# A four-layer graph network on one core: a2 squared in the second layer and copied sixteen times in DRAM, with the copies of adj and a2 issued during the recurrence

## The diff under test

adj squared is now also computed on GpSimd in the second layer's block, pair by pair, and stored to a2_rows there. The copies of adj into e_rows move from the first layer's block to the recurrence's block; behind them every 16-row piece of a2_rows is copied sixteen times into a2_copies. The recurrence's block waits for all of these. The main loop's a2 load then has 16 as its outermost dimension, so that 8 partitions each read one copy. The preparation of the last layer still squares adj for its product, but no longer stores it.

```diff
--- before.py
+++ after.py
@@ -26,6 +26,7 @@
 PAIR_ROWS = 2 * ROWS
 PPG = P // PAIR_ROWS
 SPREAD = 8
+COPIES = 16
 HPAIRS = PPG // 2
 
 
@@ -47,6 +48,7 @@
     coeff = float(np.float32(-0.5) / (width * width))
 
     e_rows = nc.dram_tensor("e_rows_dram", (B, PPG, 2 * SPREAD, ROWS * P), F32).ap()
+    a2_copies = nc.dram_tensor("a2_copies_dram", (B, PPG, COPIES, PAIR_ROWS * P), F32).ap()
     a2_rows = nc.dram_tensor("a2_rows_dram", (B, P, P), F32).ap()
     rf_parts = parts.rearrange("t b j f -> (t b) j f").rearrange("(b t) j f -> b t j f", t=3)
 
@@ -66,6 +68,8 @@
         col = sb("col", [P, 10])
         row = sb("row", [P, 6, P])
         staged = sem("adj_staged")
+        copied = sem("a2_copied")
+        a2_out = [sem(f"a2_out{u}") for u in range(2)]
         pick = sb("pick", [P, P], BF16)
         b_gate = sb("b_gate", [P, 2])
         deg = sb("deg", [P, 2, B])
@@ -229,15 +233,6 @@
                 cx.enter_context(nc.semaphore("l0_" + n))
                 for n in ("ah_ok", "xs_ok", "s_ok", "st_ok", "o_ok", "t_ok", "r_ok"))
 
-            @block.sync
-            def _(sp):
-
-                for b in range(B):
-                    rows = adjt[b].rearrange("(s r) i -> s (r i)", r=ROWS)
-                    sp.dma_start(e_rows[b].rearrange("s (h k) c -> (s h) k c", h=2),
-                                 rows.unsqueeze(1).to_broadcast([2 * PPG, SPREAD, ROWS * P])).then_inc(staged, 16)
-
-
             @block.gpsimd
             def _(pool):
                 def body(g, u, live):
@@ -319,15 +314,21 @@
             def ps(name):
                 return cx.enter_context(nc.psum_tensor("l1_" + name, [P, 2, 512], F32))
 
-            x1, x1t, gt = (tmp(n, [P, 2, 2 * P]) for n in ("x1", "x1t", "gt"))
+            x1, x1t, gt, a2 = (tmp(n, [P, 2, 2 * P]) for n in ("x1", "x1t", "gt", "a2"))
             proj = tmp("proj", [P, 2, 2, 3 * P])
 
             ps_t, ps_p = ps("ps_t"), ps("ps_p")
             ps_a = cx.enter_context(nc.psum_tensor("l1_ps_a", [P, 2, 2, 512], F32))
-            n_ok, cp_ok, g_ok, t_ok, xt_ok, p_ok, pj_ok, a_ok, ev_ok = (
+            n_ok, cp_ok, g_ok, t_ok, xt_ok, p_ok, pj_ok, a_ok, ev_ok, sq_ok = (
                 cx.enter_context(nc.semaphore("l1_" + n))
-                for n in ("n_ok", "cp_ok", "g_ok", "t_ok", "xt_ok", "p_ok", "pj_ok", "a_ok", "ev_ok"))
-
+                for n in ("n_ok", "cp_ok", "g_ok", "t_ok", "xt_ok", "p_ok", "pj_ok", "a_ok", "ev_ok", "sq_ok"))
+
+            @block.sync
+            def _(sp):
+                for g in range(PAIRS):
+                    sp.wait_ge(sq_ok, g + 1)
+                    sp.dma_start(a2_rows[2 * g:2 * g + 2].rearrange("b j f -> j b f"),
+                                 apart(a2[:, g % 2, :])).then_inc(a2_out[g % 2], 16)
 
             @block.gpsimd
             def _(pool):
@@ -338,6 +339,9 @@
                     pool.wait_ge(n_ok, g + 1)
                     nc.gpsimd.tensor_tensor(apart(gt[:, u, :]), apart(duo(adj_t, g)), twice(wt[:, OFFD, :]), ALU.mult).then_inc(g_ok, 1)
                     nc.gpsimd.tensor_copy(duo(x_all, g), x1[:, u, :]).then_inc(cp_ok, 1)
+                    if g >= 2:
+                        pool.wait_ge(a2_out[u], 16 * (g // 2))
+                    nc.gpsimd.tensor_tensor(a2[:, u, :], duo(adj_t, g), duo(adj_t, g), ALU.mult).then_inc(sq_ok, 1)
                 run_steps(pool, PAIRS, 0, body)
 
             @block.vector
@@ -428,6 +432,17 @@
 
             @block.sync
             def _(sp):
+                for b in range(B):
+                    rows = adjt[b].rearrange("(s r) i -> s (r i)", r=ROWS)
+                    sp.dma_start(e_rows[b].rearrange("s (h k) c -> (s h) k c", h=2),
+                                 rows.unsqueeze(1).to_broadcast([2 * PPG, SPREAD, ROWS * P])).then_inc(staged, 16)
+                for u in range(2):
+                    sp.wait_ge(a2_out[u], 16 * (PAIRS // 2))
+                for b in range(0, B, 2):
+                    rows = a2_rows[b:b + 2].rearrange("b (s r) i -> (b s) (r i)", r=PAIR_ROWS)
+                    sp.dma_start(a2_copies[b:b + 2].rearrange("b s k c -> (b s) k c"),
+                                 rows.unsqueeze(1).to_broadcast([2 * PPG, COPIES, PAIR_ROWS * P])).then_inc(copied, 16)
+                sp.wait_ge(copied, 16 * (B // 2))
                 sp.wait_ge(staged, 16 * B)
 
             @block.vector
@@ -693,7 +708,6 @@
                 cx.enter_context(nc.semaphore("l3p_" + n))
                 for n in ("n_ok", "cp_ok", "sq_ok", "hi_ok", "rest_ok", "mid_ok", "lo_ok", "t_ok", "xt_ok", "f_ok", "rfs_ok", "q_ok", "y_ok"))
             rf_out = [cx.enter_context(nc.semaphore(f"l3p_rf_out{u}")) for u in range(RING)]
-            a2_out = [cx.enter_context(nc.semaphore(f"l3p_a2_out{u}")) for u in range(RING)]
 
             def graphs2(t, b):
                 return (t[b:b + 2] if isinstance(b, int) else t[bass.ds(b, 2)]).rearrange("b j f -> j b f")
@@ -704,9 +718,6 @@
                 def body(g, u, live):
                     b = 2 * g if isinstance(g, int) else sp.snap(2 * g)
                     b3 = 2 * g - 6 if isinstance(g, int) else sp.snap(2 * g - 6)
-                    if live(0):
-                        sp.wait_ge(sq_ok, g + 1)
-                        sp.dma_start(graphs2(a2_rows, b), apart(a2[:, u, :])).then_inc(a2_out[u], 16)
                     if live(3):
                         j, v = g - 3, (u - 3) % RING
                         sp.wait_ge(lo_ok, j + 1)
@@ -714,7 +725,6 @@
                             sp.dma_start(graphs2(rf_parts[:, part], b3), apart(cut[:, v, part, :])).then_inc(rf_out[v], 16)
                 run_steps(sp, PAIRS, 3, body, RING)
                 for u in range(RING):
-                    sp.wait_ge(a2_out[u], 16 * ((PAIRS + RING - 1 - u) // RING))
                     sp.wait_ge(rf_out[u], 48 * ((PAIRS + RING - 1 - u) // RING))
 
             @block.gpsimd
@@ -726,7 +736,6 @@
                         pool.wait_ge(n_ok, g + 1)
                         if is_later(g, RING):
                             pool.wait_ge(q_ok, g - RING + 1)
-                            pool.wait_ge(a2_out[u], g * 4 - u * 4)
                         nc.gpsimd.tensor_tensor(a2[:, u, :], duo(adj_t, g), duo(adj_t, g), ALU.mult).then_inc(sq_ok, 1)
                         nc.gpsimd.tensor_copy(duo(x_all, g), x3[:, u % 2, :]).then_inc(cp_ok, 1)
                     if live(3):
@@ -873,9 +882,8 @@
                         sp.wait_ge(ha_ok, 2 * (r - AB) + 2)
                     if s % HPAIRS == 0:
                         load_rf(b, s // HPAIRS, taken[s // HPAIRS])
-                    src = rows_of(a2_rows, b)[s * PAIR_ROWS:(s + 1) * PAIR_ROWS]
-                    sp.dma_start(a2[:, s % AB, :].rearrange("p (j i) -> p j i", i=P),
-                                 src.partition_broadcast(P)).then_inc(a2_in[s % AB], 16)
+                    src = a2_copies[b, s].unsqueeze(1).to_broadcast([COPIES, P // COPIES, PAIR_ROWS * P])
+                    sp.dma_start(a2[:, s % AB, :], src).then_inc(a2_in[s % AB], 16)
 
                 for r in range(LEAD):
                     load_adj(r)
```

## What the kernel has to compute

```python
def _L3_gnn_ref(r, e, A, W1, b1, W2, b2, Wa, Wd1, bd1, Wd2, bd2):   # called with e = A = adj
    g = jnp.exp(coeff * (e[:, :, :, None] - offsets) ** 2)           # 64 Gaussians per edge
    h = ssp(jnp.einsum('bijg,fg->bijf', g, W1) + b1)
    Wf = jnp.einsum('bijf,gf->bijg', h, W2) + b2
    rf = jnp.einsum('bjd,fd->bjf', r, Wa)
    Wf = Wf * A[:, :, :, None]
    y = jnp.einsum('bjf,bijf->bif', rf, Wf * A[:, :, :, None])       # A enters squared: a2
    y = ssp(jnp.einsum('bif,df->bid', y, Wd1) + bd1)
    return jnp.einsum('bid,ed->bie', y, Wd2) + bd2

x = _layernorm(x + _L0_gnn_ref(x, adj, ...), axis=-1)   # graph convolution
x = _layernorm(x + _L1_gnn_ref(x, adj, ...), axis=-1)   # gated recurrence over 128 nodes
x = _layernorm(x + _L2_gnn_ref(x, adj, ...), axis=-1)   # graph convolution
x = _layernorm(x + _L3_gnn_ref(x, adj, adj, ...), axis=-1)
```

## Where the time went without the edit

| | |
|---|---|
| median of 3 runs | 4070.47 us (4034.64 to 4085.75) |
| profiled execution, its own time | 4038.24 us |
| span of the profile | 4036.5 us |
| PE busy | 3710.8 us (92%) |
| ACT busy | 3122.7 us (77%) |
| DVE busy | 2865.0 us (71%) |
| POOL busy | 155.7 us (4%) |
| DMA traffic | 874.26 MB, mean 217 GB/s |
| median time to landing, a2 load / e_rows load into `big` | 19.3 / 21.1 us |
| first load of the main loop issued | 752.11 us after the start |

### Its profile

The page is one execution under the profiler, slowest core; times in us unless marked ns, Lnnn a source line. Parts: engine busy times, 40 slices in busy tenths (PEclk is TensorE's granted clock), DMA queues, the critical chain, the costliest instruction groups (busy, mean ns, idle before and its releaser), DMA issues. The chain is left out here.

```text
span 4036.5 us, 68279 instructions
## 1 busy us (share of the span) xinstructions
PE 3710.8 (92%) x26528; PEld 2819.3 (70%) x26528; DVE 2865.0 (71%) x3740; ACT 3122.7 (77%) x3801; POOL 155.7 (4%) x261
## 2 busy tenths in 40 slices
PE   6688886699999999999999999999999999999996
PEld 6577765566677777777777767777767776777774
DVE  4235569676777777777777777777777777777778
ACT  3245554688889888899899888989889888888883
POOL 2110006300000000000000000000000000000000
PEclk9899989899999999999999999999999999999998
DMA  9400001899998989988888998889999999999892
GB/s 296 137 1 1 1 1 43 204 248 245 252 255 265 252 254 256 262 265 263 264 267 261 248 243 256 262 265 255 243 252 264 241 255 242 260 254 254 262 247 68
DMA packets 208862, 874.26 MB, mean 217 GB/s; under 512 B 45344, under 2 KB 61856, under 8 KB 142880
## 3 DMA queue, kind: packets, MB, share of 16 engines
q1 hardware_dynamic: 207952, 868.30, 79.0%
q10 hardware_dynamic: 592, 1.58, 0.1%
HBM read 855.12 MB, written 48.23 MB: 224 GB/s over the span
## 5 line engine op out<-in xcount | busy, mean ns | idle before, releaser
L924 PEld LDWEIGHTS l_ps_y<-big 128*128 128x128 f32 x16384 | 1871.0, 192 | 182.4 <-issue 182.4
L924 PE MATMUL l_ps_y<-big 128*128 128x128 f32 x16384 | 1968.7, 278 | 0.6 <-DVE big L995 0.6
L995 DVE SCALAR_TENSOR_TENSOR big<-big,adj_t 128x1024 f32<-128x1024 f32 x1024 | 1249.2, 1220 | 599.1 <-DMA adj_t<-a_rows_dram 382.4
L963 ACT ACTIVATE big<-l_ps_v,col 128x1024 f32<-128x1024 f32 x1024 | 1086.8, 1113 | 403.4 <-PE l_ps_v L899 400.4
L984 DVE TENSOR_TENSOR big<-l_ps_rf,wt 128x1024 f32<-128x1024 f32 x1024 | 1249.2, 1220 | 194.5 <-PE l_ps_rf L912 192.1
L899 PE MATMUL l_ps_v<-big,w 64*128 64x512 f32 x2344 | 552.9, 591 | 16.6 <-ACT big L954 16.4
L912 PE MATMUL l_ps_rf<-big,pick 64*128 64x512 bf16 x2048 | 395.9, 383 | 90.0 <-DMA big<-adj_parts_dram 43.2
L899 PE MATMUL l_ps_v<-l_gauss_more,w 64*128 64x512 f32 x1752 | 411.7, 589 | 0.0
L912 PEld LDWEIGHTS l_ps_rf<-big,pick 64*128 64x128 bf16 x2048 | 100.4, 93 | 445.2 <-DVE big L984 250.1
L899 PEld LDWEIGHTS l_ps_v<-big,w 64*128 64x128 f32 x2344 | 226.0, 189 | 165.3 <-issue 140.5
L950 ACT ACTIVATE big<-big,col 128x1024 f32<-128x1024 f32 x293 | 324.3, 1147 | 12.1 <-DMA big<-e_rows_dram 12.1
(11 more groups left out here) (119 smaller groups left out, 2324.3 us busy)
## 6 DMA issues: line engine op xcount, KB each, us to landing
adj_t<-a_rows_dram SPq DMA_DIRECT2D x512, 1024.0 KB, 19.3
big<-e_rows_dram SPq DMA_DIRECT2D x293, 512.0 KB, 21.1
l_gauss_more<-e_rows_dram SPq DMA_DIRECT2D x219, 512.0 KB, 20.8
e_rows_dram<-in_adjt_dram SPq DMA_DIRECT2D x64, 512.0 KB, 18.4
adj_parts_dram<-l3p_cut SPq DMA_DIRECT2D x96, 64.0 KB, 1.8
big<-adj_parts_dram SPq DMA_DIRECT2D x256, 24.0 KB
a_rows_dram<-big SPq DMA_DIRECT2D x32, 128.0 KB, 2.0
out_dram<-x_all SPq DMA_DIRECT2D x16, 256.0 KB, 2.4
```

The source lines that it names most:

```text
L924: last = nc.tensor.matmul(ps_y[:, 0:P], ws[:, w, c], ha[:, w, c], start=s == 0 and u == 0 and j == 0, stop=s == PPG - 1 and u == 1 and j = ...
L963: nc.scalar.activation(ha[:, (2 * r + u) % WS, :], ps_v[:, u, :], ACT.Softplus, bias=col[:, C_B1:C_B1 + 1]).then_inc(sp_ok, 1)
L995: nc.vector.scalar_tensor_tensor(dst, dst, -LN2, sides, ALU.add, ALU.mult).then_inc(ha_ok, 1)
```

## Expected

DMA was taken to keep the main loop from TensorE's floor. First layer -38, recurrence +33 and main loop -130 sum to -135 us, giving 3,930 us, range 3,865 to 4,070.

## Measured

The edit cost 8.0% of the run time.

| | before | after |
|---|---|---|
| median | 4055.31 us (4034.64 to 4085.75, 4 runs) | 4379.09 us (4377.24 to 4387.14, 4 runs) |
| span of the profile | 4036.5 us | 4375.4 us |
| start of the recurrence's first operation | 293.93 us | 256.65 us |
| first operation behind the recurrence's block | 571.79 us | 575.43 us |
| main loop: first load issued | 752.11 us | 755.06 us |

The ratio is 1.0796 with a 95% interval of 1.0715 to 1.0876: the kernel became 8% slower. Of the 339 us between the two spans, 336 lie in the main loop (3,219.8 us before, 3,555.8 after; 6.29 and 6.94 us a step) and 3 ahead of it. Some kernels here also have slower executions, and a ratio is taken over the fast ones alone, so it can differ from that of the two medians beside it.

What follows compares the result with a forecast made beforehand.

Steps and rivals of the forecast that it cites:

- The term of -130 us: Main loop: separate a2 copies lift the DMA rate past the need, returning two thirds or more of 165 us.
- The floor: Main loop: TensorE's own pace, 6.02 us a step or 3,082 us, 165 us less than now; DMA keeps it from there.
- First layer and recurrence: Before the main loop: moving e_rows copies gains 38 us; copies taking 306 us outlast the recurrence's arithmetic by 30 to 35.
- The rival: Writing into tiles limits, loop unchanged; a2 copies end 95 us or more after the recurrence: 4,160 us; chance 0.07 slower by over 2%.

## Review

### Why the prediction was wrong

**The cause of the loss.** The changed kernel took 4379.09 us against 4055.31 because its a2 load has a source pattern with 16 outermost and 8 repeats behind it, in place of a flat 128. With it an 8 KB packet took 569 ns in the mean from 1,500 to 3,500 us, and 440 before. With the copies, the square and the moved staging all kept and only the flat load put back, the kernel took 4036.71 us against 4036.67 (ratio 0.9961, interval 0.9912 to 1.001). With one source instead of sixteen in the 16 by 8 form it took 4367.74 us, and with one source in the form 32 by 4 4028.24. So of the 336 us that the loop lost, 328 are there with one source as well, and the other 8 lie between two single profiled executions.

**The step that failed.** The prediction said: if sixteen engines reading the same 8 KB are what makes a2 slow, separate copies lift the rate past the need; and it took that for the likeliest case, worth 130 us. The term of -130 us was measured as +336. The shared source was not what limited. Reading one piece or sixteen in the same form gave the same packets (569 ns both, in the mean), and 128 partitions reading 128 different pieces in the flat form took 3987.7 us in one execution, where the kernel before took 4010.62 to 4104.65 on the same chip. I had named the access pattern of the load in the diff and counted only what it reads, not how it is cut up: the new form was put at nothing, without a reason, and it is what cost the loop its time. The evidence that I took for the higher rate, 330 GB/s in copying adj, came from transfers inside DRAM, which write into no tile.

**What the trace of before already held.** The e_rows load had the changed form and separate sources all along. From 1,500 to 3,500 us its 4 KB packets took 270 ns, 67.5 ns per KB; the flat a2 load with its single shared source took 440 ns for 8 KB, 55 ns per KB. The load that looked like what the change was making of a2 was the slower one per byte. Set for a2, 67.5 ns per KB gives an estimate of 540 ns a packet, and with e_rows at 270 ns a step needs (540 + 270) x 8 = 6.5 us of DMA, above the mean step of 6.29: slower. It would have been a warning and no proof. The shortest packets in number took 159 ns for 4 KB and 309 for 8 KB, and the means lay 111 and 131 ns above these, so an addition per packet, whatever the form, would read nearly the same.

**The floor, right.** The prediction put TensorE's own pace at 6.02 us a step and said that DMA kept the loop from it. With the e_rows load of the kernel before made flat and given one source (values of the first half for all partitions, same bytes), the step fell to 6.06 us and the kernel to 3923.22 us, ratio 0.9707, with TensorE busy 500 of 500 us. So the gain that the prediction looked for exists, 165 us by the forecast and 3,219.8 - 3,102 = 118 us by the two loops (the forecast had a mean step of 6.35 us for the 6.29 measured, and by its own figures its 165 should read 169). It lay in how the other load is made.

**First layer and recurrence, nearly right.** Forecast was 38 us gained and 30 to 35 given back as the copies outlast the recurrence. The recurrence started at 256.65 us instead of 293.93, 37 earlier, and what follows it at 575.43 instead of 571.79, 4 later: 41 given back. Staging took from 256.6 to about 568 us, 311 us for a forecast of 306. The DMA traffic under the recurrence did not slow it: 234 VectorE operations in 100 us, 233 before.

**The rival.** The prediction's way to a slower kernel had the loop keep its time and the copies overrun the recurrence by 95 us, for 4,160 us. The copies ended some 37 us after the recurrence's arithmetic, and the loss came from the loop, for which no slower outcome was priced.

**What stays open.** Why a load with sixteen outermost is slow and one with 32 by 4 (4028.24 us) is not, and why it is not slow from the start: from 840 to 1,100 us an 8 KB packet took 522 ns before and 525 after, and all three kernels that read a2 in the 16 by 8 form had issued 50 steps about as soon as the kernel before (324 to 325 us against 320). No run puts a 16 by 8 load of a2 beside a flat one of e_rows, so whether the loss needs both loads in that form isn't known. The trace doesn't tell which engine served which partition. The Trainium skill, page "DMA: Bandwidth & Descriptors", section "The descriptor swizzle", says that in a transfer over 128 partitions each engine writes two groups of four partitions that share one port of the tile memory. The same page of the Trainium skill, section "Why a DMA increments its semaphore by 16 and not by 1", has the engines of a transfer counted from the outermost dimensions of its patterns, which would be sixteen for each of the forms here. No run here shows the split. If the sixteen entries of a 16 by 8 pattern go to one engine each, an engine writes eight neighbouring partitions. By the Trainium skill, page "SBUF — State Buffer", section "Door 1: The DMA port swizzle", these belong to two ports, each wanted by other engines too. That would fit packets that all slow down together, but no run here shows it, and it leaves the first 350 us of the loop unexplained.

### What to carry to other kernels

When a diff changes what a DMA reads, write down the access patterns of both kernels, outermost dimension first: a change of form comes along unasked, and here it cost 8% while the sources cost next to nothing. Look in the trace for a load that has the new form already and compare its packets with the old one's before pricing the gain, best at the same size of packet, or try the new form alone. Compare stretches as well as totals: a look at the first 300 us of this loop would have shown no loss. A rate taken from DRAM-to-DRAM copies is no evidence for loads into tiles.

### What the runs showed of the hardware

- A load over 128 partitions whose source pattern is 16 by 8 took 569 ns per 8 KB packet in the mean from 1,500 to 3,500 us, and in the forms 32 by 4 and flat 437 and 440 ns, with the same bytes and packets, each beside a second load in the 16 by 8 form. From 840 to 1,100 us 16 by 8 and flat were alike (525 and 522 ns).
- How one load is made changes the time of another beside it. With the e_rows load flat and from one source, in place of 16 by 8 from sixteen, its 4 KB packets fell from 270 to 161 ns and those of the untouched a2 load from 440 to 351 ns; more than half of both were then at 309 and 159 ns, the shortest that any run shows in number. DMA's busy share fell from 0.92 to 0.69.
- 128 partitions reading the same 8 KB need not be slow: the median packet took 309 ns once the other load was flat. Beside a 16 by 8 load it took 411 ns from one source and 328 from 128 sources, with means of 440 and 422; one execution of each.
- The a2 load with a two-level source pattern took 515 to 535 ns to issue on SyncE, with a flat one 320 ns.
- The kernel with TensorE busy throughout the loop repeated within 0.1% (3922.0 to 3924.77 us, 4 runs) and the one with DMA full throughout within 0.25% (4377.24 to 4387.14, 4 runs); the kernel before, where DMA and TensorE are both busy some nine tenths of the time or more, repeated within 2.4% (4010.62 to 4104.65, 7 runs). That the one causes the other was not tried.
